# Halving the last loads ahead of a projection in a Perceiver layer: context pieces, the first value chunk, the order of column sums, and who spreads the constants

**Profile.** The page is one execution under the profiler, slowest core; times in us unless marked ns, Lnnn a source line. Parts: engine busy times, 40 slices in busy tenths (PEclk is TensorE's granted clock), DMA queues, the critical chain, the costliest instruction groups (busy, mean ns, idle before and its releaser), DMA issues.

```text
span 585.9 us, 7750 instructions
## 1 busy us (share of the span) xinstructions
PE 550.5 (94%) x2939; PEld 441.2 (75%) x2939; DVE 343.6 (59%) x429; ACT 269.4 (46%) x331; POOL 40.2 (7%) x32
## 2 busy tenths in 40 slices
PE   0599888999999999999999999999999999999997
PEld 0244335888888888888888888888888888987885
DVE  8485577755766444764447644476095586587420
ACT  0887456433466343564435644345153263542310
POOL 5000000003400000000000000000000000019000
PEclk9999999999999999999999999999999999999999
DMA  8999998995664455545555455564158411968210
GB/s 353 424 422 419 421 420 334 338 341 186 225 207 145 169 187 186 176 143 174 182 186 174 143 175 183 185 244 147 70 190 308 148 39 39 319 255 253 107 37 36
DMA packets 55568, 127.30 MB, mean 217 GB/s; under 512 B 3576, under 2 KB 37368, under 8 KB 50680
## 3 DMA queue, kind: packets, MB, share of 16 engines
q1 hardware_dynamic: 54960, 122.78, 58.8%
q0 software_dynamic: 576, 4.19, 1.9%
q10 hardware_dynamic: 8, 0.00, 0.0%
HBM read 124.86 MB, written 2.10 MB: 217 GB/s over the span
## 4 chain that ended last, share of the span: by engine, by line
PE 84%; DMA 9%; DVE 3%; ACT 1%; SPq 1%; issue 1%; ACTq 0%; DVEq 0%
PE ps L1014 44%; PE ps L1034 20%; PE ps L1044 10%; DMA ctx_raw<-ctx_pieces 6%; DMA raw<-qkv_pieces 3%; PE ps L956 2%; PE ps L1105 1%; PE ps L1128 1%; PE ps L1115 1%; PE ps L1220 1%; DVE quant_rows L590 1%; PE ps L970 1%; SPq L234 1%; PE ps L1234 1%; DVE rows L637 1%
## 5 line engine op out<-in xcount | busy, mean ns | idle before, releaser
L728 DVE TENSOR_TENSOR w_lo<-raw,w_hi 128x2048 fp32r<-128x2048 f32 x80 | 189.9, 2383 | 121.3 <-ACT w_hi L420 121.2
L420 ACT ACTIVATE w_hi<-raw 128x2048 fp32r<-128x2048 f32 (+1 forms) x84 | 155.8, 1859 | 188.8 <-PE ps L1014 118.3
L1014 PE MATMUL ps<-w_hi,xT 128*128 128x512 f32 x512 | 158.8, 391 | 2.3 <-ACT w_hi L420 2.1
L1034 PE MATMUL ps<-xT,w_hi 128*128 128x512 f32 x512 | 124.0, 394 | 0.0
L1014 PEld LDWEIGHTS ps<-w_hi,xT 128*128 128x128 f32 x512 | 95.8, 188 | 23.6 <-issue 1.8
L1034 PEld LDWEIGHTS ps<-xT,w_hi 128*128 128x128 f32 x512 | 93.9, 188 | 19.8 <-issue 0.5
L1014 PE MATMUL ps<-w_lo,xT 128*128 128x512 f32 x256 | 97.7, 389 | 0.0
L1044 PEld LDWEIGHTS ps<-xT,w_lo 128*128 128x128 f32 x512 | 65.6, 191 | 2.5
L1044 PE MATMUL ps<-xT,w_lo 128*128 128x256 f32 x512 | 66.4, 283 | 0.0
L956 PE MATMUL ps<-rows,soft 128*128 128x512 f16 x128 | 50.0, 391 | 8.4 <-ACT rows L361 6.6
L1014 PEld LDWEIGHTS ps<-w_lo,xT 128*128 128x128 f32 x256 | 48.1, 188 | 9.8
(11 more groups left out here) (114 smaller groups left out, 381.1 us busy)
## 6 DMA issues: line engine op xcount, KB each, us to landing
raw<-qkv_pieces SPq DMA_DIRECT2D x96, 512.0 KB, 4.8
ctx_raw<-ctx_pieces SPq DMA_DIRECT2D x32, 1024.0 KB, 16.6
raw<-ow_pieces SPq DMA_DIRECT2D x32, 512.0 KB, 4.5
raw<-base_pieces SPq DMA_DIRECT2D x32, 512.0 KB, 5.2
x<-x_in SPq DMA_DIRECT2D x2, 1024.0 KB, 9.8
out<-x SPq DMA_DIRECT2D x8, 256.0 KB, 4.2
raw<-aw_pieces SPq DMA_DIRECT2D x8, 136.0 KB, 2.1
rows<-v_bias_in POOLq DMA_DIRECT2D x1, 1024.0 KB, 7.0
```

The source lines that it names most:

```text
L420: act.activation(dst, src, ACT.Copy).then_inc(w_hi_ready, 1)
L728: dve.tensor_tensor(dst, src, hi, ALU.subtract).then_inc(w_ready, 1)
L1014: ins = pe.matmul(ps[:, first_bank + b, :], a[:, kt, tok], w[:, j, cols], start=kt == 0 and n == 0, stop=closes and kt == KT - 1 and n == ...
L1034: pe.matmul(ps[:, (SET_B if pair else SET_A) + t, :], w_hi[:, i, cols], xT[:, kt, :, :].rearrange("p a n -> p (a n)"), start=kt == 0, stop ...
```

**Timings so far.**

- device time, median of 3 runs: 587.63 us (587.42 to 588.22)
- span of the profiled execution: 585.9 us
- TensorE busy: 550.5 us, 94%
- DVE, ACT, GpSimd busy: 59%, 46%, 7%
- HBM read: 124.86 MB
- DMA, GB/s in the slices of 14.6 us, from the first: 353, 424, 422, 419, 421, 420, 334, 338
- granted TensorE clock: 9 tenths or more in all 40 slices

**Task.**

```python
def fake_quant(x, scale, zp):
    q = jnp.clip(jnp.round(x / scale + zp), 0, 255)
    return (q - zp) * scale
...
x = x + matmul(fake_quant(layernorm(x), s1, z1), fake_quant(ctx, s2, z2))    # ctx: 2 x 2048 x 2048, f32
n = layernorm(x)
qkv = n @ attn_qkvw + attn_qkvb                                              # 2048 x 6144, f32
...
x = x + softmax(q @ k.T * hd ** -0.5) @ v @ attn_ow + attn_ob
x = x + layernorm(x) @ W_base.T + b_base + top2_experts(layernorm(x))
```

**Change tried.**

- The last two context pieces (30 and 31) are loaded by two transfers of 128 x 1024 each, with semaphores of their own, and quantised by halves; TensorE starts on each half. The last round of SyncE's loop is written out for this.
- Each piece of the first value chunk was already loaded by two transfers that counted on one semaphore. Now each half has its own, ACT rounds each half when it is there, and TensorE's high products start on the first half.
- Within a context piece (or half), TensorE makes the column sums first and then the products, where it made them in turn; DVE adds the sums to x first, as soon as they are complete, and then the products.
- The multiplication that spreads the four quantisation constants over 128 columns goes from DVE to ACT.

```diff
 BASE16 = 1024.0
 CTX_PIECES = B * CH * PIECES
 CTX_SLOTS = 2 * PIECES
+
+HALF_FROM = CTX_PIECES - 2
 
 OW0 = 3 * GROUPS
 BASE0 = OW0 + CH
...
+        ctx_half_in = [[sem(f"ctx_half_in{i}{h}") for h in range(2)] for i in range(2)]
+        v0_in = [[sem(f"v0_in{j}{h}") for h in range(2)] for j in range(PIECES)]
...
-        main_added = sem("main_added")
+        ctx_summed = sem("ctx_summed")
+        sums_added = sem("sums_added")
+        v0_half_ready = sem("v0_half_ready")
...
 
             return SET_A if n % 2 else SET_B
 
+        def half_of(half, width=PIECE):
+            return slice(half * width // 2, (half + 1) * width // 2)
+
         def columns(n):
 
             return bass.ds(n * COLS, COLS)
...
             sp.dma_start(x[:, 1, :], x_in[1, :, :]).then_inc(x_in_done[1], 16)
             for slot in range(PIECES, CTX_SLOTS):
                 ctx_piece(1, slot)
-            with sp.Fori(1, B * CH // 2) as pair:
+            def slot_free(pair, slot):
+
+                sp.wait_ge(ctx_odd if slot % 2 else ctx_even, (pair - 1) * PIECES + slot // 2 + 1)
+
+            last_pair = B * CH // 2 - 1
+            with sp.Fori(1, last_pair) as pair:
                 for slot in range(CTX_SLOTS):
-
-                    sp.wait_ge(ctx_odd if slot % 2 else ctx_even, (pair - 1) * PIECES + slot // 2 + 1)
+                    slot_free(pair, slot)
                     ctx_piece(2 * pair + slot // PIECES, slot)
+            for slot in range(CTX_SLOTS):
+                slot_free(last_pair, slot)
+                if slot < CTX_SLOTS - 2:
+                    ctx_piece(2 * last_pair + slot // PIECES, slot)
+                else:
+                    for half in range(2):
+                        sp.dma_start(ctx_raw[:, slot, half_of(half)],
+                                     ctx_pieces[B * CH - 1, slot % PIECES, :, half_of(half)])\
+                          .then_inc(ctx_half_in[slot - CTX_SLOTS + 2][half], 16)
 
 
             def straight_piece(source, c, j):
...
                 straight_piece(source, c, j)
 
             for j in range(PIECES):
-                straight_piece(qkv_pieces, 0, j)
+                for half in range(2):
+                    sp.dma_start(raw[:, j, half_of(half)], qkv_pieces[0, j, :, half_of(half)]).then_inc(v0_in[j][half], 16)
 
             def halves_piece(c, w, i):
 
...
 
 
             act.dma_start(quant_col[:, :], quant_in.rearrange("(p o) -> p o", o=1)).then_inc(quant_in_done, 16)
+            act.wait_ge(quant_ones, 1)
+            act.wait_ge(quant_in_done, 16)
+            act.activation(quant_rows[:, :], quant_rows[:, :], ACT.Copy, scale=quant_col[:, 0:1])\
+               .then_inc(quant_spread, 1)
             act.wait_ge(quant_ready, 1)
 
             ln_root(1, 0)
...
             xT_round(0, 0)
             ctx_quantise(26)
             ctx_quantise(28)
-            ctx_quantise(30)
+            act.wait_ge(ctx_used, HALF_FROM - PIECES + 1)
+            for half in range(2):
+                act.wait_ge(ctx_half_in[0][half], 16)
+                act.activation(ctx_bytes[:, 2, half_of(half), 0], ctx_raw[:, CTX_SLOTS - 2, half_of(half)], ACT.Identity,
+                               scale=inv_s2[:, 0:1], bias=quant[:, 3:4]).then_inc(ctx_even, 1)
+
+            def split_v0(j):
+                act.wait_ge(v0_in[j][0], 16)
+                act.activation(w_hi[:, j, half_of(0)], raw[:, j, half_of(0)], ACT.Copy).then_inc(v0_half_ready, 1)
+                act.wait_ge(v0_in[j][1], 16)
+                act.activation(w_hi[:, j, half_of(1)], raw[:, j, half_of(1)], ACT.Copy).then_inc(w_hi_ready, 1)
 
             def split(w, j, used=None, width=PIECE):
 
-                act.wait_ge(weights_in[j], 32 * (w + 1))
+                act.wait_ge(weights_in[j], 32 * w)
                 if used is not None:
                     act.wait_ge(w_used, used)
                 if width == PIECE:
...
 
 
             act.wait_ge(ctx_odd, CTX_PIECES // 2 - 2)
-            split(0, 0)
-            split(0, 1)
+            split_v0(0)
+            split_v0(1)
             ln_root(4, 1)
-            split(0, 2)
-            split(0, 3)
+            split_v0(2)
+            split_v0(3)
             xT_round(4, 1)
 
             for j in range(PIECES):
...
                 dve.tensor_scalar(xn, x[:, b, :], mean_var[:, b, 0:1], rstd[:, b:b + 1], ALU.subtract, ALU.mult)\
                    .then_inc(normalised, 1)
 
-            def spread_quant():
-
-                dve.memset(quant_rows[:, :], 1.0).then_inc(quant_ones, 1)
-                dve.wait_ge(quant_ones, 1)
-                dve.wait_ge(quant_in_done, 16)
-                dve.tensor_scalar(quant_rows[:, :], quant_rows[:, :], quant_col[:, 0:1], None, ALU.mult)\
-                   .then_inc(quant_spread, 1)
-
             def quant_terms():
 
                 dve.wait_ge(quant_turned, 1)
...
 
                 c = b * CH + n
                 xc = x[:, b, columns(n)]
-                dve.wait_ge(ctx_used, PIECES * (c + 1))
+
+                dve.wait_ge(ctx_summed, c + 1)
                 if not n:
                     dve.wait_ge(row_added, b + 1)
+                dve.scalar_tensor_tensor(out=xc, in0=ps[:, ctx_bank(n) + 1, :], scalar=col_scale[:, 0:1], in1=xc,
+                                         op0=ALU.mult, op1=ALU.add).then_inc(sums_added, 1)
+                dve.wait_ge(sums_added, c + 1)
+                dve.wait_ge(ctx_used, PIECES * (c + 1))
                 dve.scalar_tensor_tensor(out=xc, in0=ps[:, ctx_bank(n), :], scalar=s12[:, 0:1], in1=xc,
-                                         op0=ALU.mult, op1=ALU.add).then_inc(main_added, 1)
-                dve.wait_ge(main_added, c + 1)
-                dve.scalar_tensor_tensor(out=xc, in0=ps[:, ctx_bank(n) + 1, :], scalar=col_scale[:, 0:1], in1=xc,
                                          op0=ALU.mult, op1=ALU.add).then_inc(x1_ready, 1)
                 dve.wait_ge(x1_ready, c + 1)
                 dve.bn_stats(stats[:, b, bass.ds(n, 1), :].rearrange("p a s -> p (a s)"), xc)\
...
                                       ps[:, 4 + i, :].rearrange("p (k t) -> p k t", k=4), part,
                                       ALU.subtract).then_inc(xT_ready, 1)
 
-            spread_quant()
+            dve.memset(quant_rows[:, :], 1.0).then_inc(quant_ones, 1)
             quant_terms()
             dve.wait_ge(x_in_done[0], 16)
             for n in range(CH):
...
             ctx_quantise(27)
             ctx_quantise(29)
             x1_update(1, 2)
-            ctx_quantise(31)
+            dve.wait_ge(ctx_used, CTX_PIECES - PIECES)
+            for half in range(2):
+                dve.wait_ge(ctx_half_in[1][half], 16)
+                dve.tensor_scalar(ctx_bytes[:, 3, half_of(half), 0], ctx_raw[:, CTX_SLOTS - 1, half_of(half)],
+                                  inv_s2[:, 0:1], quant[:, 3:4], ALU.mult, ALU.add).then_inc(ctx_odd, 1)
 
             def split(w, j, width=PIECE):
 
...
 
         @block.tensor
         def _(pe):
+            def ctx_sums(b, n, bank, j, steps, done=False):
+                for k in steps:
+                    kt = j * KP + k
+                    ins = pe.matmul(ps[:, bank + 1, :], ones_h[:, :], ctx_q[:, j, k * COLS:(k + 1) * COLS],
+                                    start=kt == 0, stop=kt == KT - 1)
+                if done:
+                    ins.then_inc(ctx_summed, 1)
+
+            def ctx_products(b, n, bank, j, steps):
+                for k in steps:
+                    kt = j * KP + k
+                    ins = pe.matmul(ps[:, bank, :], xqT[:, b, kt, :], ctx_q[:, j, k * COLS:(k + 1) * COLS],
+                                    start=kt == 0, stop=kt == KT - 1)
+                return ins
+
             def ctx_chunk(b, n, bank0):
 
                 c = b * CH + n
                 for j in range(PIECES):
-                    pe.wait_ge(ctx_odd if j % 2 else ctx_even, 2 * c + j // 2 + 1)
-                    for k in range(KP):
-                        kt = j * KP + k
-                        moving = ctx_q[:, j, k * COLS:(k + 1) * COLS]
-                        for lhsT, bank in ((xqT[:, b, kt, :], bank0), (ones_h[:, :], bank0 + 1)):
-                            ins = pe.matmul(ps[:, bank, :], lhsT, moving,
-                                            start=kt == 0, stop=kt == KT - 1)
+                    quantised = ctx_odd if j % 2 else ctx_even
+                    if c * PIECES + j < HALF_FROM:
+                        pe.wait_ge(quantised, 2 * c + j // 2 + 1)
+                        parts = (range(KP),)
+                    else:
+                        parts = (range(KP // 2), range(KP // 2, KP))
+                    for half, steps in enumerate(parts):
+                        if len(parts) > 1:
+                            pe.wait_ge(quantised, 2 * c + 2 + half)
+                        ctx_sums(b, n, bank0, j, steps, done=steps[-1] == KP - 1 and j == PIECES - 1)
+                        ins = ctx_products(b, n, bank0, j, steps)
```

(8 more changed lines are left out.)

**Effect.** New time over old: 0.9974, so close to no change.

The changed kernel takes 586.29 us (median of 12 runs, 586.00 to 586.93), where the kernel before takes 587.65 us (median of 12 in the same comparison). The ratio is 0.9974, with a 95% interval of 0.9966 to 0.9981: 1.5 us less by the ratio, 1.1 to 2.0 us by its interval. It is faster by over 0.2% at the ratio itself, though the slow end of its interval, 0.9981, lies just inside 0.2%, and the predicted 585.8 us was 0.5 us too low.

What follows compares the result with a forecast made beforehand. The full HBM stream was taken to set the pace, then the distance from the last bytes to TensorE's work. Savings of 0.95 and 1.05 us summed to 2.0; the forecast was 585.8 us, range 584.9 to 587.2.

Steps and rivals of the forecast that it cites:

- just in time: Before batch 1's transposes: halved context pieces and sums added ahead bring the normalised rows from 99.42 to about 98 us.
- the lead from spreading the constants on ACT: Near the start: moving DVE's 6.40 us to ACT gives engines some us, counted as nothing since they wait for the same bytes.
- the half itself: Behind value piece 2's last byte: halving saves about 0.95 us of rounding and 1.05 us of high products, 2.0 us together.
- the stall at the low parts: At batch 1's low parts, after the transposes: TensorE may wait some tenths of a us, the likeliest loss.
- just met: Batch 1's low parts, ending at 104.31 us, move by only 0.95 us; TensorE reaches them at about 103.35 us.
- the landing: End of the value chunk's load: does not move, since the DMA engines are full at 415 GB/s.
- worst case: In the saturated load stream: halved context transfers and changed issue order land all pieces 3 us later, 588.9 us; slower 0.05.

**Why the prediction was right, and where it was 0.5 us off.**

- **Main cause.** The kernel is 1.4 us faster because the value chunk is rounded and used by halves, which shortens the distance from the last bytes of its third piece to the transposes of batch 1, from 3.93 us to 2.15 us; after them TensorE hardly waits. With the value pieces whole again, and all else of the change kept, nothing of the gain was left (588.25 us beside 587.94 of before, ratio 1.0007, interval 0.9998 to 1.0016). Its transposes began at 101.11 us, before at 100.56; about 0.24 us of that is an estimate for a fall of the granted clock at this place, which no other kernel has, the rest a later landing, so the gain is gone without the fall too.
- **A second chain takes 0.5 us of it, unless it is shortened too.** The transposes also need the normalised rows of batch 1, which follow from the last context piece through DVE. The prediction said that context halves and sums ahead would bring these rows "just in time", from 99.42 to about 98 us, and they ended at 97.88. That agreement is partly luck: the savings it listed (0.7 and about 1 us by the halves, 0.75 by the sums) add up to 2.45 us and would give 97.0. Measured against the kernel with value halves and the spreading on ACT (rows at 99.65), the halves alone brought 1.22 us, the sums alone 0.74, and both together 1.77. With the value halves alone the rows ended at 99.62 us, the transposes waited 0.51 us for them, and the kernel gained 0.8 us (587.10 beside 587.94). With context pieces whole but the sums ahead, and with context halves but the sums in turn, the ratio was 0.9974 and 0.9972, that of the whole change: either is enough, and the other is then without effect on the time. With the sums ahead alone it is just enough: the rows end at 98.91 us, and the transposes begin at 98.99.
- **The loads.** The prediction said that the full stream sets when the pieces land and that the lead from spreading the constants on ACT would be lost. So it was: the constants were ready 4.7 us earlier, yet with the spreading on ACT added to the value halves the last context piece was quantised from 89.19 us, from 89.18 without it, and the time was 587.40 us, not less than the 587.10 without it. The 0.3 us between the two are within the spread of the runs.
- **First term that was mis-sized: the half itself.** The sum counted 0.95 us saved in the rounding and 1.05 in the products, 2.0 together. A half of 128 x 1024 takes ACT 1.06 us, not the 0.95 of half a whole one (1.91), so the rounding gave 0.85. From the end of the rounding to the transposes it was 2.02 us before and is 1.09 now, so the products gave 0.93. The distance shrank by 1.78 us.
- **Second term: the stall at the low parts.** The prediction named it as the likeliest loss, with some tenths. It was 0.2 us. Before, DVE had batch 1's low parts ready at 104.31 us and TensorE wanted them at 105.03; now they end at 103.57, and TensorE takes its first batch-1 product at 103.63. The low parts moved by 0.74 us, not by the 0.95 of the prediction: the last half of value piece 3 is rounded from 99.51 us, where the whole piece was rounded from 99.11. The prediction had TensorE reach them at 103.35 and called them "just met"; but 105.03 less its own 2.0 us is 103.0, 0.3 us before the low parts at its 103.35, so this wait followed from the profile before and its own sum. The waits of the changed kernel from 102 to 105 us have the row

```profile
PEld ps L1068 <- DVE xT L700: 0.3, 1, 0.3
```

  that the kernel before has not. From the start of the transposes to ACT's next rounding, which waits until TensorE has used the first value piece, it is 7.45 us before (100.56 to 108.01) and 7.68 after (99.07 to 106.75); so 0.23 us are given back there. The lines of the timelines, two of before and one of after:

```profile
105.03 0.39 PE L1014 MATMUL ps<-w_hi,xT 128*128 128x512 f32 x1
...
108.01 1.92 ACT L420 ACTIVATE w_hi<-raw 128x2048 fp32r<-128x2048 f32 x1 [4.75 <-PE ps L1014]
```

```profile
106.75 1.92 ACT L457 ACTIVATE w_hi<-raw 128x2048 fp32r<-128x2048 f32 x1 [4.23 <-PE ps L1068]
```

- **Third term: the landing.** The prediction held that the end of the load would not move. In the profile after, value piece 2 is rounded from 96.92 us, before from 96.63, 0.29 us later. A second profile of the kernel before has 96.79, so about half of it also appears between two profiles of one kernel; the rest was not settled.
- **The sum.** The transposes begin 1.49 us earlier: 1.78 from the distance, less 0.29 for the landing in this pair of profiles. Less 0.23 at the low parts, that is 1.26 us. Nothing else comes in for 400 us: a block of 72 products in the final linear layer, the same in both kernels, begins 1.25 us earlier. The chain of waits shows it, before and after:

```profile
510.72 16.40 PE ps L1014 x72
```

```profile
509.47 16.40 PE ps L1068 x72
```

  From the transposes to this block it is 410.16 or 410.17 us in all three profiles of kernels with whole value pieces, and 410.40 to 410.47 in all five with halves. The medians of the device time differ by 1.36 us. The prediction's terms gave 2.0 us and its forecast 1.8; it does not say what the 0.2 between them is for. Its worst case, all pieces 3 us later, is 588.8 us by its own terms and not 588.9.
- **A spread that is not the change's.** From the start of that block to the start of DVE's last addition it takes 71.66 us before and 71.70 after, but 71.17 to 72.06 over the eight profiles. The unchanged kernel had 71.66 and 71.95. The two kernels with value halves, with and without the spreading on ACT, have 71.22 and 72.02, although their transposes begin within 0.02 us of each other. So single times differ by up to 0.8 us for a reason at the end of the kernel, which was not followed; a difference of some tenths between two kernels is better read from where the block begins.

In the Trainium skill, "Perfetto Trace Analysis", section "Optimizing Scalar/DVE Operations", it says that where ACT or DVE is not saturated but causes bubbles on other engines, "breaking up instructions may allow work to be completed sooner", and that each instruction has a fixed cost of its own. The traces agree with both: ACT is 46% busy over the whole span, the distance shrank by 1.78 us, and two halves take 2 x 1.06 = 2.12 us of ACT where the whole took 1.91, so each cut costs 0.2 us of that engine.

**What to carry to other kernels.**

Where a full stream of loads feeds an engine that then works without a pause, the time is the landing of the last piece plus the distance from it to that engine, so cut the piece that stands last before that work: a cut is worth about half of each step behind the landing, less the fixed cost of one more instruction. Here all four value pieces were cut; that the third alone would do was not tried. List every chain that meets at the point which ends last, here the value piece and the normalised rows, and shorten the second one only as far as the first allows; where two edits shorten it, one of them may do. Time won early in a stage that the loads fill is not time won.

**What the runs showed of the hardware.**

- **A small DVE instruction ended only with the GpSimd memset beside it.** The kernel before multiplies 4 x 128 numbers in 6.40 us; on ACT the same takes 0.40, behind a table load of 1.28. In the kernel before:

```profile
1.57 6.92 POOL L294 MEMSET rows<- 128x8192 f16 x1
2.17 6.40 DVE L590 TENSOR_SCALAR quant_rows<-quant_rows,quant_col 4x128 f32<-4x128 f32 x1 [1.16 <-DMA quant_col<-quant_in]
```

  The DVE instruction ends at 8.57 us, 0.08 after the memset's 8.49. After the change the memset is as long (1.56 to 8.48 us), and DVE's copy, reciprocals and products of one to four columns, from 4.26 to 5.63 us, run beside it in 0.13 to 0.16 us each. The Trainium skill, "SBUF — State Buffer", section "Who interferes with whom", says that a `tensor_scalar` can run in a two-port mode, and that such an instruction and GpSimd share a pair of ports as an exclusive lock: whichever comes second is blocked until the first is done. The trace agrees for the 6.40 us, which began 0.60 us after the memset. No run separates the cause, and nothing of it shows in the time.
- **The clock fell after pauses of 2.77 and 2.14 us, but not after every such pause.** With value pieces whole beside context halves, TensorE stood idle for 2.77 us, and then worked at a granted clock of 0.50, the 1.2 GHz level, from about 94 to 97.4 us. In the changed kernel, a wait of 2.14 us in the middle of the context stage, 5.8 us behind one of 0.69, was followed by a granted clock of 0.50 from 56 to 58 us. The kernel with value halves and the spreading on ACT has the same fall, and its last context piece is quantised no later (89.19 us, beside 89.18 in the kernel without fall and spreading), so there the fall costs nothing. In two other kernels TensorE waited 2.13 and 2.14 us at the same place and the clock stayed at 1.00. These stretches of the profile after show the fall (length, busy time of TensorE, weight loads, DVE, ACT and GpSimd, granted clock, DMA share, GB/s):

```profile
52.00:54.00 2.00, 0.62 (x3) 0.10 (x1) 0.00 (x0) 2.00 (x2) 0.00 (x0) 1.00 1.00 418
54.00:56.00 2.00, 1.24 (x5) 0.57 (x6) 1.72 (x2) 0.62 (x1) 0.00 (x0) 0.89 1.02 426
56.00:58.00 2.00, 2.00 (x6) 0.76 (x5) 1.90 (x4) 1.23 (x1) 0.00 (x0) 0.50 0.97 406
```

  Before the value chunk, the value halves shorten the pause from 2.77 us to 0.62, all else of the change kept, and the granted clock stays at 1.00 from 88 to 100 us. In the kernel before the pause is 1.37 us, and the clock stays at 1.00 too.
